# An adaLN transformer block on 8 cores: score products on the 64 partitions of their head group, with two groups' queries transposed at once

## The chip, the cores and the metric

One Trainium2 chip, the kernel on 8 of its cores. Every core computes 128 of the 1024 tokens from its own copy of all inputs; there is no exchange between cores. The time is that of the slowest core in device microseconds.

## What is computed

One block: modulation of x by six vectors made from `c`, attention with 16 heads of 16 in 4 groups (keys and values are shared by the 4 heads of a group, and head n of the reference uses group n mod 4), then a mixture of 8 experts of which each token takes 2.

```python
mod = (silu(c) @ wmod).reshape(1, 6, 1, -1)             # sa, ca, ga, sb, cb, gb
h = layernorm(x) * (1 + ca) + sa
q, k, v = split(h @ Wqkv + bqkv)                        # 256, 64, 64 columns
k, v = tile(k, 4 groups -> 16 heads), tile(v, ...)
prob = softmax(einsum('bqhd,bkhd->bhqk', q, k) / 16)
x = x + ga * (einsum('bhqk,bkhd->bqhd', prob, v) @ Wout + bout)
h = layernorm(x) * (1 + cb) + sb
# router: top 2 of 8; experts: clipped gate and up, gate * sigmoid(1.702 gate) * (up + 1), down
x = x + gb * (mixture of the two experts of h)
```

x is 1024 x 256, all in float32; each expert has 256 x 512 and 256 x 256 weights.

## The kernel before

Each engine has its own program, written out by hand, and semaphores join them. A score is the product of one head's query block (128 tokens of this core) with keys of all 1024 tokens. The products take `F32R` operands, so queries and keys are split in a high part that this format holds exactly and a low part. These parts, the ones and the negated maximum make up four blocks of 16 rows per group, so a group's operand is 64 rows high. `k_op` holds the keys of two groups (a slot) on its 128 partitions; `rows_of(g)` says which half is that of group g. The queries `qx[:, g]` have zeros in the other half, so a product over all 128 rows gives only group g's scores.

The scores are made twice:

- For the maxima: `half_scores(n, half)` (L962) multiplies head n's queries (stationary) with 512 keys into one of three banks, and VectorE reduces it (`half_max`, L696). 16 heads x 2 halves make 32. Their query operand `q_max` is made by `query_rows_for_max(g)` (four transposes, L920) and ScalarE's copy (`query_operand`, L461), for each of 4 groups.
- For the exponentials: after a group's maxima VectorE splits the negated maximum in two columns of `qx` (`split_shift`, L730 to L736). `shift_rows` (L980) transposes the group's four blocks again, ScalarE copies them to `q_exp` (L489), and `unit_scores(u, kt, part)` (L993) makes the scores of 128 keys (stationary) against the queries of up to four heads into one of three other banks. ScalarE takes the exponential (L498). `values` (L1008) multiplies four key tiles' values, 32 columns each, in four column strips of one bank.

TensorE's order is written out. Ahead of the loop stand the first scores of heads 0 to 3 with key and query transposes between them. Then it runs over (group, part): the units (0,0), (0,1), (1,1), (2,1), (3,1), each with 8 key tiles `kt`. In each step it issues the next step's score product and then what `BETWEEN[unit][kt]` lists: `("head", n)` is both halves of head n's maxima, `values`, `shift` (transposes for the exponentials), `norm` (head sums' transposes, `head_rows`, L1018), `gate` (modulation gate products, L1049), `scale`, `residual` (L1031) and `attnT` (L1024). Each of these waits in the order in which it stands; a maximum's product waits until its bank is reduced.

VectorE's order is: three first halves, then for each head what is left of both halves; a split after heads 1, 3, 7, 11 and 15; the head sums of group 0 (`normalise_heads`, L705 to L709) after head 13; later conversions of expert weights (`gu_high_part`, L720).

GpSimd splits the low part of the experts' gate and up weights (L372, parts 0 to 15, two per expert), the gates, then the down weights (L404) and the second layer norm's deviation (L330). Parts 6 to 13 go to `queries`, the memory of `q_max` and `q_exp`, and part 14 and 15 to `keys`. So they wait for score products. The experts' stage begins at about 73 us: per expert a bias product of 40 rows (L1103, `gate_up_bias`), six products of 128 rows (L1131 to L1136), transposes (L1147) and the down products (L1157, L1164).

Of the kernel before, what the change touches and what calls it, by code (L numbers as in the profile page):

```python
# [7 lines left out]
F32 = mybir.dt.float32  # L8
F32R = mybir.dt.float32r
# [6 lines left out]
P = 128  # L16
# [63 lines left out]
def adaln_block(nc, first, x, wmod_a, wmod_b, wqkv, rows, wout, rwt, bgu, bdown, wgu, wdown, out):  # L80

    with ExitStack() as ctx:
# [40 lines left out]
        def w_down(e):  # L123
# [31 lines left out]
        q_max, q_exp = (queries[:, i * G * HPG * P:(i + 1) * G * HPG * P].rearrange("p (g i t) -> p g i t", g=G, t=P)  # L155
                        for i in range(2))
        v_op = sb("v_op", [P, KT, G, VW])
# [27 lines left out]
        size = C * 2 * INNER  # L185
        later = [queries[:, i * size:(i + 1) * size] for i in range(EXPERTS - GU_LOW_FIRST - 1)] + [keys[:, T:T + size]]
        gu_low = [gu_low_own[:, e, :, :] for e in range(GU_LOW_FIRST)] + [m.rearrange("p (c n) -> p c n", c=C) for m in later]
# [75 lines left out]
        def rows_of(g):  # L263

            return (g % 2) * (P // 2)

# [50 lines left out]
        def _(pool):  # L317
# [39 lines left out]
            def gu_low_part(i):  # L357

                e, c = divmod(i, C)
                if i < GU_HIGH_ACT:  # L360
                    pool.wait_ge(gu_hi, i + 1)
                else:
                    pool.wait_ge(gu_hi_dve, i - GU_HIGH_ACT + 1)

                g = i - GU_LOW_FIRST * C
# [58 lines left out]
        def _(act):  # L424
# [27 lines left out]
            def query_high(g):  # L452

                at = rows_of(g)
                nc.scalar.copy(qx[:, g, :, at:at + 2 * HD].rearrange("p i (b d) -> p i b d", d=HD),
                               q_f[:, :].rearrange("p (i g a d) -> p g i a d", g=G, a=1, d=HD)[:, g].to_broadcast(
                                   [P, HPG, 2, HD])).then_inc(q_hi, 1)

            def query_operand(g):
                act.wait_ge(qx_full, g + 1)  # L460
                nc.scalar.copy(q_max[:, g, :, :], ps[:, Q_BANKS[g], :].rearrange("p (i t) -> p i t", t=P)).then_inc(q_ready, 1)  # L461

# [126 lines left out]
        def _(dve):  # L589
# [89 lines left out]
            for g in range(G):  # L679
                at = rows_of(g)  # L680
                dve.wait_ge(q_hi, g + 1)
                nc.vector.tensor_tensor(qx[:, g, :, at + 3 * HD:at + 4 * HD],
                                        q_f[:, :].rearrange("p (i g d) -> p g i d", g=G, d=HD)[:, g, :, :],
                                        qx[:, g, :, at:at + HD].bitcast(F32), ALU.subtract).then_inc(q_lo, 1)
            key_values(1)
# [36 lines left out]
            def split_shift(step, u, part):  # L722

                heads = heads_of(u, part)
                at = rows_of(u) + 2 * HD
                hi, lo = qx[:, u, heads, at:at + 1], qx[:, u, heads, at + 1:at + 2]
                n = slice(HPG * u + heads.start, HPG * u + heads.stop)
# [4 lines left out]

                dve.wait_ge(qx_full, u + 1)
                nc.vector.tensor_copy(hi, minus_max).then_inc(shift_hi, 1)
# [126 lines left out]
        def _(pe):  # L861
# [55 lines left out]

            def query_rows(bank, g):
                for i in range(HPG):
                    last = nc.tensor.transpose(ps[:, bank, i * P:(i + 1) * P], qx[:, g, i, :].bitcast(F32), ident)  # L920
                return last

# [9 lines left out]

            def query_rows_for_max(g):
                pe.wait_ge(q_hi, g + 1)
                pe.wait_ge(q_lo, g + 1)
                query_rows(Q_BANKS[g], g).then_inc(qx_full, 1)

            key_rows(0, 0)

            pe.wait_ge(mod_a_ready, 2)  # L940
            query_rows_for_max(0)
            key_rows(0, 1)
# [5 lines left out]
            def half_scores(n, half):  # L948

                g, i = divmod(n, HPG)  # L950
                at = max_step(n, half)
                pe.wait_ge(k_ready_dve, 1)
                if at:

                    pe.wait_ge(k_ready_act, 1 + half * (1 + g // 2))
                pe.wait_ge(q_ready, g + 1)
# [8 lines left out]
            def head_scores(n):  # L965
                for half in range(HALVES):
                    half_scores(n, half)

# [5 lines left out]
            def shift_rows(u, part):  # L974
# [4 lines left out]
                for i in range(HPG)[heads_of(u, part)]:  # L979
                    last = nc.tensor.transpose(ps[:, 7, i * P:(i + 1) * P], qx[:, u, i, :].bitcast(F32), ident)  # L980
                last.then_inc(misc_full, 1)

            def unit_scores(u, kt, part):

                n, heads = score_step(u, kt, part), heads_of(u, part)
                cols = slice(heads.start * P, heads.stop * P)
                if n == 0:
                    pe.wait_ge(q_ready, G)
# [56 lines left out]
            def gate_chunk(b, c):  # L1045

                pe.wait_ge(q_ready, G)
                at = (0, 3 * D)[b]
# [23 lines left out]
            steps = {"head": head_scores, "values": values, "shift": shift_rows, "norm": head_rows, "attnT": attention_rows,  # L1072
                     "gate": gate_chunk, "scale": mod_b_scales, "residual": residual}
# [113 lines left out]

Q_BANKS = (7, 5, 6, 4)

# [48 lines left out]
```

## Time and profile before

| | us |
|---|---|
| median of 3 runs | 107.62 (105.63 to 108.21) |
| the profiled execution | 106.62 |
| span of its slowest core (core 4) | 104.5 |
| spans of the other cores | 101.4 to 103.4 |
| TensorE, VectorE, ScalarE, GpSimd busy | 86.5, 74.4, 51.2, 56.0 |

The span runs from the first to the last instruction of a core; what lies around it, 2.1 us here, is launch and end. TensorE's busy time is made of instructions whose ends are modelled and overlap, so the steps from start to start say more than the durations.

### The profile page before, as it was taken

The page shows a single profiled execution, that of the slowest core. Times are in us where ns is not written, and L with a number is a line of the kernel's source. Part 1 is how long each engine was busy: PE and PEld are TensorE (multiplying, and loading weights), DVE is VectorE, ACT ScalarE, POOL GpSimd, SP SyncE. Part 2 cuts the span into 40 slices and gives each one's busy share as a digit, 9 for nine tenths or more (in the row PEclk, how much of TensorE's full clock was granted, in tenths as well). Part 3 has the DMA queues.
Part 4 walks back from the last instruction along what each step waited for, and adds up shares of the span by engine and source line. Part 5 has one row for each costly group of instructions (what it writes and reads, how often), then busy time and mean ns, then how long its engine had stood idle before and what let it go on. Part 6 is the DMA issues. An engine that isn't in the chain of part 4 may idle for free.

```text
span 104.5 us, 1675 instructions; the slowest of 8 cores (101.4 to 104.5 us)
## 1 busy us (share of the span) xinstructions
PE 86.5 (83%) x539; PEld 65.1 (62%) x539; DVE 74.4 (71%) x175; ACT 51.2 (49%) x112; POOL 56.0 (54%) x57
## 2 busy tenths in 40 slices
PE   0930999999969599996999999849997899996680
PEld 0920998979859485653545464648784567795670
DVE  0425636899898999799994648754799998639631
ACT  4000305273768589895669899601321344445200
POOL 7021314992005739999996595982059222677200
PEclk9997555799999999999999999999999999999759
DMA  2789979939896008970000000000000000000001
GB/s 58 103 84 320 337 188 350 374 97 345 248 342 207 3 3 207 326 254 22 0 0 0 6 0 0 3 0 0 6 0 0 0 0 0 3 0 0 0 0 50
DMA packets 2648, 10.28 MB, mean 98 GB/s; under 512 B 440, under 2 KB 704, under 8 KB 1744
## 3 DMA queue, kind: packets, MB, share of 16 engines
q1 hardware_dynamic: 2640, 10.18, 33.5%
q8 instruction: 4, 0.07, 0.2%
q14 instruction: 4, 0.03, 0.1%
HBM read 10.05 MB, written 0.13 MB: 97 GB/s over the span
## 4 chain that ended last, share of the span: by engine, by line
PE 54%; DVE 24%; DMA 8%; ACT 6%; issue 4%; SPq 1%; DVEq 0%
DMA w_mod_a<-in_wmod_a 8%; DVE neg_half L696 7%; PE ps L1008 7%; PE ps L993 7%; PE ps L905 5%; PE ps L865 4%; PE ps L1157 3%; PE ps L962 3%; DVE probs L825 3%; PE ps L1103 3%; PE ps L1131 3%; DVE probs L832 2%; PE ps L1018 2%; PE ps L1147 2%; PE ps L980 2%
## 5 line engine op out<-in xcount | busy, mean ns | idle before, releaser
L696 DVE TENSOR_REDUCE neg_half<-ps 128x1 f32<-128x512 f32 x32 | 20.4, 684 | 1.3 <-PE ps L962 1.2
L498 ACT ACTIVATE probs<-ps 128x512 f32<-128x512 f32 (+1 forms) x40 | 19.2, 521 | 3.4 <-PE ps L993 3.0
L993 PE MATMUL ps<-queries,keys 128*128 128x512 f32 (+1 forms) x40 | 15.3, 417 | 0.2 <-ACT probs L498 0.2
L962 PE MATMUL ps<-keys,queries 128*128 128x512 f32 x32 | 11.8, 426 | 1.1 <-DVE neg_half L696 1.1
L372 POOL TENSOR_TENSOR queries<-early,gu_high 128x512 fp32r<-128x512 f32 x8 | 10.8, 1377 | 3.3 <-DVE gu_high L720 3.3
L993 PEld LDWEIGHTS ps<-queries,keys 128*128 128x128 f32 x40 | 7.3, 188 | 6.0 <-issue 2.5
L330 POOL TENSOR_TENSOR rstd<-var_eps,minus_half 128x2 f32<-128x2 f32 (+1 forms) x5 | 3.7, 738 | 13.4 <-DVE var_eps L599 13.4
L372 POOL TENSOR_TENSOR gu_low_own<-gu_first,gu_high 128x512 fp32r<-128x512 f32 x4 | 5.1, 1282 | 10.6 <-ACT gu_high L512 10.6
L871 PE MATMUL ps<-first_sb 128*128 128x128 f32 x46 | 8.0, 334 | 2.9 <-DMA first_sb<-in_first 2.9
L1008 PE MATMUL ps<-probs,v_op 128*32 128x256 f32 x128 | 9.6, 389 | 0.0
L871 PEld LDWEIGHTS ps<-first_sb 128*128 128x128 f32 x46 | 7.5, 247 | 2.9 <-DMA first_sb<-in_first 2.9
L404 POOL TENSOR_TENSOR down_parts<-w_mod_b,down_parts 128x512 fp32r<-128x512 f32 x4 | 5.2, 1331 | 5.0 <-DVE score L809 5.0
L571 ACT CAST gu_low_own<-ps 128x256 fp32r<-128x256 f32 x8 | 3.0, 370 | 8.7 <-PE ps L1147 8.7
L962 PEld LDWEIGHTS ps<-keys,queries 128*128 128x128 f32 x32 | 5.8, 188 | 2.2 <-issue 1.8
L865 PE MATMUL ps<-silu_rep,w_mod_a 128*128 128x1 f32 x16 | 3.5, 351 | 4.3 <-DMA w_mod_a<-in_wmod_a 4.3
L1131 PE MATMUL ps<-gu_high,keys 128*128 128x512 f32 x16 | 6.8, 425 | 0.0
L418 POOL TENSOR_TENSOR gu_low_own<-probs,gu_low_own 128x256 fp32r<-128x256 f32 x4 | 3.2, 796 | 6.7 <-ACT probs L573 6.7
L434 ACT ACTIVATE early<-x_sb,minus_mean,rstd 128x256 f32<-128x256 f32 x4 | 2.4, 602 | 8.8 <-DVE minus_mean L616 8.8
L1157 PE MATMUL ps<-down_parts,gu_low_own 128*128 128x256 f32 x32 | 6.3, 328 | 0.0
L865 PEld LDWEIGHTS ps<-silu_rep,w_mod_a 128*128 128x128 f32 x16 | 3.5, 330 | 4.5 <-issue 4.5
L832 DVE SCALAR_TENSOR_TENSOR probs<-probs,half_score 128x256 f32<-128x256 f32 x8 | 6.0, 753 | 0.3
L404 POOL TENSOR_TENSOR down_parts<-gu_first,down_parts 128x512 fp32r<-128x512 f32 x4 | 5.3, 1347 | 1.2 <-ACT down_parts L535 1.2
(144 smaller groups left out, 201.6 us busy)
## 6 DMA issues: line engine op xcount, KB each, us to landing
early<-in_wgu SPq DMA_DIRECT2D x3, 1024.0 KB, 6.4
x_sb<-in_x SPq DMA_DIRECT2D x4, 256.0 KB, 7.8
w_mod_b<-in_wmod_b SPq DMA_DIRECT2D x1, 1024.0 KB, 10.2
gu_first<-in_wgu SPq DMA_DIRECT2D x1, 1024.0 KB, 12.5
w_mod_b<-in_wdown SPq DMA_DIRECT2D x1, 1024.0 KB, 6.6
gu_first<-in_wdown SPq DMA_DIRECT2D x1, 1024.0 KB, 8.4
w_mod_a<-in_wmod_a SPq DMA_DIRECT2D x1, 512.0 KB, 8.2
w_qkv<-in_wqkv SPq DMA_DIRECT2D x1, 384.0 KB, 7.2
```

The costliest lines, as they stand in the source:

```text
L372: nc.gpsimd.tensor_tensor(gu_low[e][:, c, :], w_gu[e // 2][:, e % 2, c, :], gu_high[:, e, c, :].bitcast(F32), ALU.subtract).then_inc(gu_lo, 1)
L404: nc.gpsimd.tensor_tensor(down_low[:, e % DOWN_BUFS], w_down(e), down_high[:, e % DOWN_BUFS].bitcast(F32), ALU.subtract).then_inc(down_lo, 1)
L498: nc.scalar.activation(probs[:, quad % PROB_BUFS, kt % 4, cols], ps[:, MAX_BANKS + n % SCORE_BANKS, cols], ACT.Exp, scale=1.0 / HD).then_i ...
L696: nc.vector.tensor_reduce(neg_half[:, half, n:n + 1], ps[:, at % MAX_BANKS, :], AXIS_X, ALU.max, negate=True).then_inc(max_done, 1)
L832: nc.vector.scalar_tensor_tensor(act_sb[:, e % 2, :], glu_sb[:, e % 2, :], half_score[:, e:e + 1], up_sb[:, e % 2, :], ALU.mult, ALU.mult) ...
L865: last = nc.tensor.matmul(col, w[:, c, at:at + P], silu_rep[:, c, 0:1], start=(c == 0), stop=(c == C - 1))
L871: nc.tensor.matmul(ps[:, bank, 0:P], ident, ident, start=True, stop=True)
L962: nc.tensor.matmul(ps[:, at % MAX_BANKS, :], q_max[:, g, i, :], k_op[:, g // 2, half * BLK:(half + 1) * BLK], start=True, stop=True).then_ ...
L993: nc.tensor.matmul(ps[:, MAX_BANKS + n % SCORE_BANKS, cols], k_op[:, u // 2, kt * P:(kt + 1) * P], q_exp[:, u, heads, :].rearrange("p i t ...
L1008: last = nc.tensor.matmul(ps[j * VW:(j + 1) * VW, 6, cols], v_op[:, 4 * part + j, u, :], probs[:, quad % PROB_BUFS, j, cols], start=(part ...
L1131: nc.tensor.matmul(ps[:, bank, :], h2_high[:, c, :], gu_high[:, e, c, :], start=False, stop=False)
L1157: nc.tensor.matmul(ps[:, 0, 0:D], actT_high[:, e % 2, c, :], part[:, e % DOWN_BUFS, c, :], start=False, stop=False)
```

## The change

Each score product now uses only the 64 partitions of its group. The other half of a query block is no longer zero but holds the slot's second group, so one set of four transposes makes the maxima's operand for two groups: 8 transposes and 2 copies in place of 16 and 4. `q_max` and `q_exp` become one buffer `q_op` with a slot for two groups; `shift_rows` still transposes four blocks per group, and ScalarE's copy takes only the group's 64 partitions. The halves are given out so that group 0 and 3 lie on rows 0 to 63 and group 1 and 2 on 64 to 127 (the host permutes the key columns of the weights for it). In `BETWEEN` a head's two maxima are now single steps, mostly one behind each unit's score product. GpSimd's parts no longer wait for the maxima; parts 12 to 15 wait for the last score product. VectorE's split for an odd group also waits for the transposes of the group before it.

```diff
-    (0, 0): ((("scale",),), (("head", 4),), (("gate", 0, 1),), (("head", 5),), (("shift", 0, 1), ("gate", 1, 0)), (),
-             (("head", 6),), (("gate", 1, 1),)),
-    (0, 1): ((("head", 7),), (), (), (("head", 8),), (("values", 0, 0),), (("shift", 1, 1), ("head", 9)), (("values", 0, 1),),
-             (("head", 10),)),
-    (1, 1): ((), (), (("head", 11), ("values", 1, 0), ("values", 1, 1)), (("head", 12),),
-             (("shift", 2, 1), ("head", 13), ("norm", 0)), (("values", 2, 0),), (("head", 14),), (("values", 2, 1),)),
-    (2, 1): ((("head", 15),), (("values", 3, 0),), (("values", 3, 1),), (), (("shift", 3, 1),), (("values", 4, 0),), (("norm", 1),),
-             (("values", 4, 1),)),
+    (0, 0): ((("scale",),), (("max", 4, 0),), (("max", 4, 1), ("gate", 0, 1)), (("max", 5, 0),),
+             (("max", 5, 1), ("shift", 0, 1), ("gate", 1, 0)), (("max", 6, 0),), (("max", 6, 1),), (("gate", 1, 1),)),
+    (0, 1): ((("max", 7, 0),), (("max", 7, 1),), (), (("max", 8, 0),), (("max", 8, 1), ("values", 0, 0)),
+             (("max", 9, 0), ("shift", 1, 1)), (("max", 9, 1), ("values", 0, 1)), (("max", 10, 0),)),
+    (1, 1): ((("max", 10, 1),), (("max", 11, 0),), (("max", 11, 1), ("values", 1, 0), ("values", 1, 1)), (("max", 12, 0),),
+             (("max", 12, 1), ("shift", 2, 1), ("norm", 0)), (("max", 13, 0), ("values", 2, 0)), (("max", 13, 1),),
+             (("max", 14, 0), ("values", 2, 1))),
+    (2, 1): ((("max", 14, 1),), (("max", 15, 0), ("values", 3, 0)), (("max", 15, 1), ("values", 3, 1)), (), (("shift", 3, 1),),
+             (("values", 4, 0),), (("norm", 1),), (("values", 4, 1),)),
...
-        qx = sb("qx", [P, G, HPG, P], F32R)
+        qx = sb("qx", [P, SLOTS, HPG, P], F32R)
...
-            return (g % 2) * (P // 2)
+            return (g % 2 ^ g // 2) * (P // 2)
...
-                if 0 <= g < G:
-                    pool.wait_ge(max_full, HALVES * HPG * (g + 1))
-                if G <= g < 2 * G:
-                    pool.wait_ge(score_full, score_step(g - G + 1, 0, 0 if g - G else 1))
-                if g == 2 * G:
+                if i == (EXPERTS - 2) * C:
                     pool.wait_ge(score_full, score_step(G, 0, 0))
...
-            for g in range(1, G):
-                query_operand(g)
+            query_operand(1)
...
-                nc.scalar.copy(q_exp[:, u, heads, :], ps[:, 7, heads.start * P:heads.stop * P].rearrange(
+                rows = group_rows(u)
+                nc.scalar.copy(q_op[rows, u // 2, heads, :], ps[rows, 7, heads.start * P:heads.stop * P].rearrange(
...
+                if u % 2:
+                    dve.wait_ge(misc_full, misc_count(("shift", u - 1, 1)))
...
-                nc.tensor.matmul(ps[:, at % MAX_BANKS, :], q_max[:, g, i, :], k_op[:, g // 2, half * BLK:(half + 1) * BLK],
+                rows = group_rows(g)
+                nc.tensor.matmul(ps[:, at % MAX_BANKS, :], q_op[rows, g // 2, i, :], k_op[rows, g // 2, half * BLK:(half + 1) * BLK],
...
-                nc.tensor.matmul(ps[:, MAX_BANKS + n % SCORE_BANKS, cols], k_op[:, u // 2, kt * P:(kt + 1) * P],
-                                 q_exp[:, u, heads, :].rearrange("p i t -> p (i t)"), start=True, stop=True).then_inc(score_full, 1)
+                nc.tensor.matmul(ps[:, MAX_BANKS + n % SCORE_BANKS, cols], k_op[rows, u // 2, kt * P:(kt + 1) * P],
+                                 q_op[rows, u // 2, heads, :].rearrange("p i t -> p (i t)"), start=True, stop=True).then_inc(score_full, 1)
...
-            query_rows_for_max(1)
+            query_rows(1)
             half_scores(0, 1)
-            query_rows_for_max(2)
             half_scores(1, 1)
-            pe.wait_ge(k_ready_act, 2)
-            query_rows_for_max(3)
             half_scores(2, 1)
             shift_rows(0, 0)
-            head_scores(3)
+            half_scores(3, 0)
+            half_scores(3, 1)
```

## Rows read from the trace of the kernel before

**Rows 1.** Span; busy us of PE, PEld, DVE, ACT, POOL by stretch, clock, DMA.
```profile
span 104.5 us, 1675 instructions; the slowest of 8 cores (101.4 to 104.5 us)
...
26.40:35.20 8.80, 7.76 (x50) 6.51 (x50) 8.03 (x17) 6.46 (x15) 2.52 (x2) 1.00 0.72 231
35.20:48.20 13.00, 11.41 (x74) 7.39 (x74) 12.11 (x25) 10.62 (x26) 10.45 (x9) 1.00 0.54 163
56.10:65.60 9.50, 9.50 (x91) 4.86 (x90) 5.39 (x13) 8.54 (x18) 7.30 (x6) 1.00 0.01 2
```

**Rows 2.** The chain that ended last: start us, us, what.
```profile
26.87 3.40 DVE neg_half L696 x5
...
40.51 0.38 PE ps L993
...
43.79 0.24 PE ps L962
...
48.31 0.64 PE ps L980 x4
...
50.51 0.57 PE ps L1008 x8
...
61.69 0.43 PE ps L1031 x2
...
67.67 1.32 DVE attn L709
```

**Rows 3.** TensorE in order of time, first scores and last shift: start us, us, instruction.
```profile
26.37 0.47 PE L962 MATMUL ps<-keys,queries 128*128 128x512 f32 x1
...
27.03 0.48 PE L962 MATMUL ps<-keys,queries 128*128 128x512 f32 x1
...
28.37 0.48 PE L962 MATMUL ps<-keys,queries 128*128 128x512 f32 x1
...
55.97 0.60 PE L980 MATMUL ps<-first_sb,qx 128*128 128x128 f32 x4
```

**Rows 4.** TensorE in order of time in the experts' stage.
```profile
84.33 0.44 PE L1147 MATMUL ps<-first_sb,probs 128*128 128x128 f32 x2
84.70 0.49 PE L1103 MATMUL ps<-b_gu,pick 40*128 40x512 f32 x1
85.12 0.50 PE L1131 MATMUL ps<-gu_high,keys 128*128 128x512 f32 x1
85.46 0.40 PE L1132 MATMUL ps<-queries,keys 128*128 128x512 f32 x1
85.69 0.40 PE L1131 MATMUL ps<-gu_high,keys 128*128 128x512 f32 x1
...
87.33 0.38 PE L1147 MATMUL ps<-first_sb,probs 128*128 128x128 f32 x2
...
88.40 0.39 PE L1132 MATMUL ps<-queries,keys 128*128 128x512 f32 x1
```

**Rows 5.** VectorE in order of time.
```profile
33.83 1.22 DVE L734 CAST qx<-neg_max 128x2 fp32r<-128x2 f32 x1
...
35.23 5.05 DVE L696 TENSOR_REDUCE neg_half<-ps 128x1 f32<-128x512 f32 x8
...
48.08 2.47 DVE L696 TENSOR_REDUCE neg_half<-ps 128x1 f32<-128x512 f32 x4
...
51.15 1.05 DVE L709 TENSOR_TENSOR attn<-summed,rden 128x64 f32<-128x64 f32 x1
52.13 2.63 DVE L696 TENSOR_REDUCE neg_half<-ps 128x1 f32<-128x512 f32 x4
...
55.20 0.17 DVE L736 TENSOR_TENSOR qx<-neg_max,qx 128x4 fp32r<-128x4 f32 x1
```

**Rows 6.** GpSimd in order of time.
```profile
52.08 2.58 POOL L372 TENSOR_TENSOR queries<-early,gu_high 128x512 fp32r<-128x512 f32 x2
...
66.20 2.69 POOL L372 TENSOR_TENSOR keys<-early,gu_high 128x512 fp32r<-128x512 f32 x2
```

More of the change, by code:

```diff
@@ L151, in adaln_block @@
         q_f = sb("q_f", [P, D])
-        qx = sb("qx", [P, G, HPG, P], F32R)
+        qx = sb("qx", [P, SLOTS, HPG, P], F32R)
         queries = sb("queries", [P, 2 * G * HPG * P], F32R)
-        q_max, q_exp = (queries[:, i * G * HPG * P:(i + 1) * G * HPG * P].rearrange("p (g i t) -> p g i t", g=G, t=P)
-                        for i in range(2))
+        q_op = queries[:, 0:SLOTS * HPG * P].rearrange("p (s i t) -> p s i t", s=SLOTS, t=P)
         v_op = sb("v_op", [P, KT, G, VW])
@@ L185, in adaln_block @@
         size = C * 2 * INNER
-        later = [queries[:, i * size:(i + 1) * size] for i in range(EXPERTS - GU_LOW_FIRST - 1)] + [keys[:, T:T + size]]
+        later = [queries[:, i * size:(i + 1) * size] for i in (1, 2, 3, 0)] + [keys[:, T:T + size]]
         gu_low = [gu_low_own[:, e, :, :] for e in range(GU_LOW_FIRST)] + [m.rearrange("p (c n) -> p c n", c=C) for m in later]
@@ L263, in rows_of, with group_rows @@
         def rows_of(g):
-            return (g % 2) * (P // 2)
+            return (g % 2 ^ g // 2) * (P // 2)
+        def group_rows(g):
+            return slice(rows_of(g), rows_of(g) + P // 2)
         block = ctx.enter_context(nc.Block())
@@ L454, in query_high, with query_operand @@
                 at = rows_of(g)
-                nc.scalar.copy(qx[:, g, :, at:at + 2 * HD].rearrange("p i (b d) -> p i b d", d=HD),
+                nc.scalar.copy(qx[:, g // 2, :, at:at + 2 * HD].rearrange("p i (b d) -> p i b d", d=HD),
                                q_f[:, :].rearrange("p (i g a d) -> p g i a d", g=G, a=1, d=HD)[:, g].to_broadcast(
                                    [P, HPG, 2, HD])).then_inc(q_hi, 1)
-            def query_operand(g):
-                act.wait_ge(qx_full, g + 1)
-                nc.scalar.copy(q_max[:, g, :, :], ps[:, Q_BANKS[g], :].rearrange("p (i t) -> p i t", t=P)).then_inc(q_ready, 1)
+            def query_operand(slot):
+                act.wait_ge(qx_full, slot + 1)
+                nc.scalar.copy(q_op[:, slot, :, :], ps[:, Q_BANKS[slot], :].rearrange("p (i t) -> p i t", t=P)).then_inc(q_ready, 1)
             def key_operand(half, slot):
@@ L725, in split_shift @@
                 at = rows_of(u) + 2 * HD
-                hi, lo = qx[:, u, heads, at:at + 1], qx[:, u, heads, at + 1:at + 2]
+                hi, lo = (qx[:, u // 2, heads, at + i:at + i + 1] for i in range(2))
                 n = slice(HPG * u + heads.start, HPG * u + heads.stop)
@@ L916, in key_rows, with query_rows @@
                 last.then_inc(kx_full, 1)
-            def query_rows(bank, g):
+            def query_rows(slot):
+                pe.wait_ge(q_hi, 2 * slot + 2)
+                pe.wait_ge(q_lo, 2 * slot + 2)
                 for i in range(HPG):
-                    last = nc.tensor.transpose(ps[:, bank, i * P:(i + 1) * P], qx[:, g, i, :].bitcast(F32), ident)
-                return last
+                    last = nc.tensor.transpose(ps[:, Q_BANKS[slot], i * P:(i + 1) * P], qx[:, slot, i, :].bitcast(F32), ident)
+                last.then_inc(qx_full, 1)
             transpose_half(0)
@@ L955, in half_scores @@
                     pe.wait_ge(k_ready_act, 1 + half * (1 + g // 2))
-                pe.wait_ge(q_ready, g + 1)
+                pe.wait_ge(q_ready, g // 2 + 1)
                 if at >= MAX_BANKS:
@@ L979, in shift_rows @@
                 for i in range(HPG)[heads_of(u, part)]:
-                    last = nc.tensor.transpose(ps[:, 7, i * P:(i + 1) * P], qx[:, u, i, :].bitcast(F32), ident)
+                    last = nc.tensor.transpose(ps[:, 7, i * P:(i + 1) * P], qx[:, u // 2, i, :].bitcast(F32), ident)
                 last.then_inc(misc_full, 1)
@@ L986, in unit_scores @@
                 cols = slice(heads.start * P, heads.stop * P)
+                rows = group_rows(u)
                 if n == 0:
-                    pe.wait_ge(q_ready, G)
+                    pe.wait_ge(q_ready, SLOTS)
                 if kt == 0:
@@ L1045, in gate_chunk @@
             def gate_chunk(b, c):
-                pe.wait_ge(q_ready, G)
+                pe.wait_ge(q_ready, SLOTS)
                 at = (0, 3 * D)[b]
@@ L1061, in _ @@
             pe.wait_ge(v_ready, 2)
-            query_rows_for_max(1)
+            query_rows(1)
             half_scores(0, 1)
-            query_rows_for_max(2)
             half_scores(1, 1)
-            pe.wait_ge(k_ready_act, 2)
-            query_rows_for_max(3)
             half_scores(2, 1)
             shift_rows(0, 0)
-            head_scores(3)
+            half_scores(3, 0)
+            half_scores(3, 1)
             gate_chunk(0, 0)
-            steps = {"head": head_scores, "values": values, "shift": shift_rows, "norm": head_rows, "attnT": attention_rows,
+            steps = {"max": half_scores, "values": values, "shift": shift_rows, "norm": head_rows, "attnT": attention_rows,
                      "gate": gate_chunk, "scale": mod_b_scales, "residual": residual}
@@ L1184, in _ @@
             down(EXPERTS - 1)
-Q_BANKS = (7, 5, 6, 4)
+Q_BANKS = (7, 5)
 K_BANKS = ((0, 1), (4, 3))
@@ L1214 @@
     wdown = np.asarray(L0_ffn_down_proj).reshape(EXPERTS, IC, P, D).transpose(2, 0, 1, 3)
+    order = np.concatenate([np.arange(D)] + [D + g * HD + np.arange(HD) for g in (0, 1, 3, 2)] + [D + KV + np.arange(KV)])
+    wqkv, bqkv = np.asarray(L0_attn_Wqkv)[:, order], np.asarray(L0_attn_bqkv)[order]
     shared = {
@@ L1218 @@
         "wmod_b": np.ascontiguousarray(wmod[:, :, 2 * D:]),
-        "wqkv": by_partition(L0_attn_Wqkv),
-        "rows": np.concatenate([np.asarray(L0_attn_bqkv), np.asarray(L0_attn_bout), np.asarray(L0_ffn_router_bias)]),
+        "wqkv": by_partition(wqkv),
+        "rows": np.concatenate([bqkv, np.asarray(L0_attn_bout), np.asarray(L0_ffn_router_bias)]),
         "wout": by_partition(wout),
```

16 lines of the change are left out of this document (4 added, 12 removed).

## The prediction

> **What bounds the kernel now.** I read three views in this order: the busy time by stretch, the chain that ended last, and the order of time on each engine.
>
> The span is 104.5 us, in an execution of 106.62 us [rows 1]. What the change touches lies from 26.4 to 65.6 us. I cut this at the waits of the chain. From 26.4 to 48.2 VectorE is busy 20.1 of 21.8 us; TensorE 19.2; ScalarE 17.1. From 56.1 to 65.6 TensorE is busy all of 9.5 us, with ScalarE at 8.5 [rows 1]. The chain says the same [rows 2]. It opens with five reductions (26.87, 3.40 us), waits at 48.17 for the reductions and splits of group 2, and from the transposes at 48.31 and 49.61 on it is TensorE alone until 65.56 (no wait in between). So time lost on VectorE before 48.2 counts in full, and so does time lost on TensorE after 49.6. After 65.6 a short tail follows, in which one multiply of VectorE takes 1.32 us.
>
> **What row halves cost and give.** The change makes each score product use 64 rows of the array, while the transposes, gate products and the residual product stay at 128 rows and the value products at 32 columns. In the old kernel scores, transposes and gates all have one shape. The start shows it [rows 3]: score to score, with four transposes between them, 0.66 us (26.37 to 27.03). That is 0.23 us for a score product (the steady pitch of 85.46 to 85.69, [rows 4]) and 0.11 for a transpose. No switch is paid.
>
> The price of a switch has its row too. In the expert stage the bias product L1103 has 40 rows and lies between transposes and products of 128 [rows 4]. Two transposes start at 84.33, the bias product at 84.70, the next product at 85.12 and the one after it at 85.46: 1.13 us. Without a switch it would be 2 x 0.11 + 2 x 0.23 = 0.68. There and back therefore costs 0.45 us; the same sum for the expert after it (87.33 to 88.40) gives 0.39. I take 0.42, some 0.2 each way. The Trainium skill, page "TensorEngine Tiling (Array Packing)", section Tiling Modes, says that changing the tiling mode (not only the tile) drains the engine. By that rule the price is real for every neighbour of another shape; the trace agrees with 0.39 to 0.45 us for 40 rows against 128. It does not show 64 rows, so the bounds are 0 and 0.45; I stay near the top, since 40 rows are the nearest case.
>
> The gain: an exponentials' score product and a maximum's in the other half may run side by side. No row of before shows two row halves at once. The value products show it for columns: eight passes of 32 columns in 0.57 us [rows 2], where two passes of the residual product at full width take 0.43 (61.69). So a pair costs between 0.23 and 0.46 us; I take 0.25, by the value products. The same skill's page "TensorE: Matmul & The Clock Gate", Part 3, says that products in distinct row groups run concurrently. By its rule a pair would take hardly more than one product, which is what I took from the rows.
>
> **The first scores (26.4 to 35.2).** In the old order four transposes stand between any two of the first six scores, so TensorE feeds VectorE every 0.67 us, hardly slower than its own pitch of 0.63 (eight reductions in 5.05 us, [rows 5]). Removed: 8 of the 12 query transposes ahead of 29.7 us and two ScalarE copies; both lay beside the reductions, so they give nothing unless reductions were waiting. Three sets of transposes stay between the first four scores, each now with a switch there and back: 3 x 0.42 = 1.26 us. The fourth score (half 1 of head 0), at 28.37 before, comes at 29.63. Its reduction starts 0.50 us later as the first did (26.37 to 26.87), at 30.13; two reductions end at 30.13 + 0.63 + 0.68 = 31.44. Before they ended at 30.27. **+1.15 us**; without a price for the switch it would be -0.1. Behind the split wait the transposes, ScalarE's copy, its conversion of weights and with that GpSimd's first subtraction, beside which one step of VectorE's split takes 1.22 us until 35.05 [rows 5]. That whole knot shifts along.
>
> **The middle (35.2 to 48.2).** Eight reductions run back to back; then the chain goes through ScalarE and TensorE to head 10's reductions. Part of it by the new order, from the score of 40.51: pair 0.40, values 0.57, pair 0.42, shift 0.44 + 0.20, pair 0.42, values 0.57, score 0.33 = 3.35, so head 10's first maximum is issued at 43.86, against 43.79 before [rows 2]. Scale and gate products get switches too (0.42 each), but ScalarE's exponentials cover them; if not, 0.3 us. **0**, with -0.2 to +0.3 as ends.
>
> **48.2 to 56.1: the maxima come later.** Times here are in the old clock. Old: with the shift at 48.31 both maxima of head 12 and 13 are already queued, so VectorE runs 48.08 to 50.55 without a gap, then the head sums (their multiply takes 1.05 us at 51.15 and ends as GpSimd's subtractions of 52.08 begin, [rows 5, 6]), then four more, and the last split ends at 55.37. TensorE comes to these transposes at 55.97 [rows 3], so 0.6 us to spare. New: head 13 is split over steps 5 and 6. Its first half is issued behind the head transposes at 50.2, reduced from 50.7 to 51.35; the second at 51.2, reduced from 51.7 to 52.35. VectorE idles 1.35 + 0.35 us. The head sums come to their multiply 0.6 us later (as from 50.55 to 51.15), at 52.95; there it meets GpSimd's subtraction of 52.08 (two of them in 2.58, [rows 6]), which both engines' shift leaves in place, and is done at 53.45. Four reductions (2.63) and the split (0.6): 56.68, the transposes at 56.8 instead of 55.97. **+0.85 us** (from +0.4 without the stall to +1.6 with a full one). TensorE meanwhile saves four separate maxima, 4 x 0.23 = 0.92 us, minus one switch; all of it ends in this wait, so a pair that isn't concurrent costs little here.
>
> **56.1 to 65.6: TensorE alone.** No maximum is left, so nothing pairs up. New switches: out of the shift transposes 0.2; around the head sums of group 1, around the residual product, around the head sums of group 2, 3 x 0.42. Values already paid theirs. **+1.45 us**; ends 0 and 1.6. ScalarE's 8.5 of 9.5 us busy does not hide it, since each score has to wait for its turn.
>
> **The tail.** GpSimd now does parts 12 to 15 only behind the last score product, where before part 12 came earlier and part 15 ended at 68.89 [rows 6]. Part 12 moves into a gap in which GpSimd had waited for VectorE's conversion of part 13; that wait is as before, so parts 13 to 15 and the deviation behind them stay where they were, and so does the multiply of 67.67 that ends at 68.99 with them (1.32 us, [rows 2]). **0**, with -0.5 to +0.1 as ends, since this stall is near the length of one part (1.35 us) already and another alignment can hardly make it longer.
>
> **Sum.** 1.15 + 0 + 0.85 + 1.45 + 0 = +3.45 us. The profiled execution of 106.62 becomes 110.1. Its time is 1.0 under the median of the runs shown (107.62; they spread from 105.63 to 108.21). On the median: **111.1 us**, 3.2% slower.
>
> **The rivals.**
>
> *Half a price.* The rows of L1103 come from a dense place. Where TensorE has waits of its own, a switch may overlap them. With 0.2 per excursion: +0.55, 0, +0.65, +0.7 = +1.9, so 109.5. For it: before 48.2 TensorE is busy less than VectorE [rows 1]. Against: the last stretch has no waits.
>
> *No price (the other side: not slower).* One mechanism: products of 64 rows follow those of 128 without a loss, in the score and transpose sequence at the start and in the last stretch. Then -0.1 at the start and nothing in the last stretch. What is left is the later order of head 13, which VectorE's 0.6 us to spare covers in part: +0.65. 108.2. It decides once an excursion costs under 0.1 us. If the two long stalls of VectorE (1.22 us at 33.83, 1.32 at 67.67, each for an operation of 0.2 like the one at 55.20, [rows 2, 5]) went as well, 2.1 less: 106.1. With the shorter stall of the head sums gone too it would be under 105.5. For it: no row shows 64 against 128. Against: [rows 4].
>
> *The halves don't run side by side.* Each pair costs 0.46. Three pairs from 40.5 to 44 lie on the chain (+0.7); those from 50 to 55 are mostly in the wait (+0.2). 112.0. For it: no row shows row halves together. Against: the columns do.
>
> **How the numbers follow.** Forecast 0.55, half a price 0.22, no price 0.12, not side by side 0.11. Slower by over 2% (about what a measurement of this kernel can tell from no change) begins at 109.8: most of the forecast (0.47), the last rival (0.11), a little of the half price (0.05): 0.63. Faster by over 2% is under 105.5: the no-price case with the stalls gone, 0.06. The rest, 0.31, is within 2%. The range reaches down through half a price to no price with part of a stall gone, 107.3, and up past the case without pairs, 112.6. The forecast's own range is 109.8 to 112.2.
>
> **What would show it.** Score to score at the start 1.08 us instead of 0.66; the reduction of head 1's second half ending 1.2 us after 30.27. Maxima of head 12 and 13 with gaps of VectorE over 1 us between them, and a wait of the group 3 shift transposes for L736's successor. Score products beside the head transposes of group 1 and 2 with 0.2 us more before and behind them, and this stretch 1.4 us longer. Pairs starting under 0.05 us apart. The prediction is wrong if 64 rows next to 128 cost nothing, if the maxima of head 13 reach VectorE early, or if GpSimd's stalls of VectorE move by more than a microsecond.

## The result, and the profile after

| | before | after |
|---|---|---|
| median of the runs | 107.19 us (4 runs) | 118.31 us (4 runs, 117.97 to 118.78) |
| profiled execution | 106.62 us | 117.97 us |
| span of its slowest core | 104.5 us | 116.2 us (the others 109.0 to 116.0) |
| mean granted TensorE clock by core | 0.93 to 1.00 | 0.85 to 0.92 |

The ratio is 1.1173 (95% interval 1.1104 to 1.1241): 11.7% slower, where I had forecast 3.2%. The range ended at 112.6. The ratio compares only fast executions, in which neither die lagged and the time was near the kernel's fastest, so it is not the quotient of the two medians.

The line numbers of the changed kernel are a few lower: the maxima's products are L961, the exponentials' L989, the shift transposes L975, the gate products L1045, the values L1004, the head sums' transposes L1014, the reductions L695.

Busy time by stretch of the slowest core (core 2), cut at the waits of its chain; the columns are those of [rows 1]:

```profile
25.00:31.50 6.50, 4.89 (x26) 2.94 (x25) 5.15 (x12) 2.48 (x5) 0.00 (x0) 0.98 0.86 290
31.50:45.60 14.10, 14.03 (x43) 7.95 (x42) 7.20 (x14) 7.18 (x19) 5.60 (x5) 0.50 0.10 25
45.60:58.50 12.90, 12.21 (x54) 5.71 (x54) 8.61 (x16) 7.25 (x16) 12.49 (x12) 0.50 0.36 145
58.50:65.20 6.70, 5.92 (x30) 2.62 (x30) 3.00 (x6) 2.86 (x5) 1.17 (x1) 0.50 0.00 0
68.70:79.60 10.90, 10.90 (x90) 4.94 (x91) 5.80 (x15) 8.23 (x17) 7.38 (x6) 1.00 0.01 2
```

The column that [rows 1] had at 1.00 throughout is what changed. From 31.5 to 65.2 us the granted clock is 0.50, which is 1.2 instead of 2.4 GHz. In these 33.7 us TensorE is busy 32.2, and VectorE, which had set the pace here, is busy about half of the time and waits. The waits of VectorE from 26 to 70 us say for whom:

```profile
DVE neg_half L695 <- PE ps L961: 13.7, 17, 2.6
DVE scale_b L751 <- PE ps L866: 2.1, 1, 2.1
```

Before, the reductions waited 1.2 us for these products in all. TensorE in order of time, first at full and then at half clock:

```profile
25.42 0.50 PE L961 MATMUL ps<-keys,queries 64*128 64x512 f32 x1
25.85 0.66 PE L916 MATMUL ps<-first_sb,early 128*128 128x128 f32 x4
26.44 0.50 PE L961 MATMUL ps<-keys,queries 64*128 64x512 f32 x1
...
28.48 0.96 PE L961 MATMUL ps<-keys,queries 64*128 64x512 f32 x3
31.04 0.49 PE L975 MATMUL ps<-first_sb,qx 128*128 128x128 f32 x2 [1.61 <-DVE qx L737]
31.46 1.22 PE L961 MATMUL ps<-keys,queries 64*128 64x512 f32 x2
32.61 1.22 PE L1045 MATMUL ps<-w_mod_b,silu_rep 128*128 128x256 f32 x2
...
63.15 0.79 PE L989 MATMUL ps<-queries,keys 64*128 64x512 f32 x1
63.15 0.79 PE L961 MATMUL ps<-keys,queries 64*128 64x512 f32 x1
```

Score to score at the start is 1.02 us, against 0.66 in [rows 3]. Before the clock fell TensorE had run score products of half the rows with a switch on either side, had issued the last of them by about 29 us and had then stood still for 1.61 us until the split of group 0 came. The wait is not needed for the fall: on core 3 the clock fell at about 27.9 us, ahead of the wait (1.21 us up to 31.83), when TensorE had been busy 3.69 of 3.80 us; core 1 did the same at 28.2.

```profile
24.00:27.80 3.80, 3.69 (x25) 2.69 (x23) 3.02 (x7) 2.38 (x5) 0.00 (x0) 1.00 1.00 282
27.80:31.80 4.00, 2.81 (x8) 1.54 (x8) 2.59 (x7) 0.98 (x2) 0.00 (x0) 0.51 0.93 295
...
31.83 0.66 PE L975 MATMUL ps<-first_sb,qx 128*128 128x128 f32 x2 [1.21 <-DVE qx L737]
```

The pair at 63.15 starts in one moment, so opposite halves do run side by side.

Where the 11.7 us of span came from, by the distances between the same points: the first score comes 0.95 us earlier (25.42 instead of 26.37), the shift transposes of group 0 at the same time as before (31.04, 31.00 before). From there to the shift transposes of group 3 it is 37.6 us (68.67) instead of 25.0 (55.97, [rows 3]): +12.7. The stretch in which TensorE is alone is 10.9 us instead of 9.5 [rows 1]: +1.4. The rest, -2.4, is behind it:

```profile
68.67 0.63 PE ps L975 x4
...
78.07 1.48 PE ps L1004 x24
...
81.65 0.35 DVE attn L708
```

The multiply that had been held for 1.32 us [rows 2] takes 0.35, and the core shown before had 3.4 us of half clock near its end (an estimate of what that cost: 1.3 us), which this one had not. These are two different cores, 4 and 2. The first score comes anywhere between 24.45 and 26.45 us on the eight cores before and between 24.31 and 25.92 after, so the 0.95 us is mostly a difference between the cores shown.

The step from the shift transposes of group 0 to those of group 3 is the better measure of the clock: before it is 25.0 us on every core, after it depends on how much of it lies at half clock. Cores 1 and 7, with 13.5 and 13.7 us at half clock, need 6.6 us more; cores 0, 5 and 6, with 23.9, need 10.4 to 10.6 more; core 2, with all 34.1 us from 31.3 on, needs 12.7. A straight line through the eight cores gives 0.30 us for each us at half clock and 2.8 us more at none. That is an estimate, and no core was seen at none; by it some 10 of core 2's 12.7 us are the clock.

### The profile page after: what moved, and what is told of

It is laid out like the page before. It is cut to its first block, busy times and chain, and to the rows that moved or that the text cites. A ratio compares the mean times of both kernels' runs of the same rounds, so it can differ in the third digit from the quotient of the medians.

```text
span 116.2 us, 1647 instructions; the slowest of 8 cores (109.0 to 116.2 us)
## 1 busy us (share of the span) xinstructions
PE 98.7 (85%) x531; PEld 64.9 (56%) x531; DVE 72.3 (62%) x175; ACT 50.6 (44%) x110; POOL 55.1 (47%) x57
## 4 chain that ended last, share of the span: by engine, by line
PE 61%; DVE 22%; DMA 7%; issue 3%; ACT 3%; SPq 1%; DVEq 0%
PE ps L989 10%; DMA w_mod_a<-in_wmod_a 7%; PE ps L1004 6%; PE ps L961 6%; PE ps L866 5%; DVE neg_half L695 4%; PE ps L1045 4%; PE ps L975 3%; PE ps L1014 3%; DVE probs L826 2%; PE ps L1097 2%; PE ps L1125 2%; PE ps L906 2%; PE ps L1151 2%; DVE probs L833 2%
## 5 line engine op out<-in xcount | busy, mean ns | idle before, releaser
L695 DVE TENSOR_REDUCE neg_half<-ps 128x1 f32<-128x512 f32 x32 | 21.1, 687 | 13.7 <-PE ps L961 13.7
L497 ACT ACTIVATE probs<-ps 128x512 f32<-128x512 f32 (+1 forms) x40 | 19.3, 513 | 13.3 <-PE ps L989 12.7
L989 PE MATMUL ps<-queries,keys 64*128 64x512 f32 (+1 forms) x40 | 19.0, 536 | 0.3 <-ACT probs L497 0.3
L961 PE MATMUL ps<-keys,queries 64*128 64x512 f32 x32 | 18.6, 640 | 0.0
L989 PEld LDWEIGHTS ps<-queries,keys 64*128 64x128 f32 x40 | 9.1, 261 | 12.1 <-issue 6.1
L1004 PE MATMUL ps<-probs,v_op 128*32 128x256 f32 x128 | 12.2, 481 | 0.0
L961 PEld LDWEIGHTS ps<-keys,queries 64*128 64x128 f32 x32 | 7.7, 272 | 1.1 <-issue 0.7
L1004 PEld LDWEIGHTS ps<-probs,v_op 128*32 128x32 f32 x128 | 3.2, 122 | 5.6 <-issue 3.1
L975 PE MATMUL ps<-first_sb,qx 128*128 128x128 f32 x16 | 4.0, 382 | 2.5 <-DVE qx L737 2.5
```

Source lines behind the costliest of these rows:

```text
L497: nc.scalar.activation(probs[:, quad % PROB_BUFS, kt % 4, cols], ps[:, MAX_BANKS + n % SCORE_BANKS, cols], ACT.Exp, scale=1.0 / HD).then_i ...
L695: nc.vector.tensor_reduce(neg_half[:, half, n:n + 1], ps[:, at % MAX_BANKS, :], AXIS_X, ALU.max, negate=True).then_inc(max_done, 1)
L961: nc.tensor.matmul(ps[:, at % MAX_BANKS, :], q_op[rows, g // 2, i, :], k_op[rows, g // 2, half * BLK:(half + 1) * BLK], start=True, stop=T ...
L1004: last = nc.tensor.matmul(ps[j * VW:(j + 1) * VW, 6, cols], v_op[:, 4 * part + j, u, :], probs[:, quad % PROB_BUFS, j, cols], start=(part ...
```

## The experiments

I had two theories. A: score products on 64 rows, with the switches of shape around them, leave TensorE too little to do, and its clock falls. B: the new order and the transposes for two groups make waits, and these lower the clock or cost the time themselves.

**The rows without the rest of the change.** The kernel before with both kinds of score products cut to their 64 rows; no change of order, halves, transposes or buffers. This also puts a switch of shape wherever a score product stands next to a transpose.

```diff
+                rows = slice(rows_of(g), rows_of(g) + P // 2)
-                nc.tensor.matmul(ps[:, at % MAX_BANKS, :], q_max[:, g, i, :], k_op[:, g // 2, half * BLK:(half + 1) * BLK],
+                nc.tensor.matmul(ps[:, at % MAX_BANKS, :], q_max[rows, g, i, :], k_op[rows, g // 2, half * BLK:(half + 1) * BLK],
```

(and the same in `unit_scores`)

> The kernel before with nothing changed but that both kinds of score products take the 64 rows of their group; the result is the same. Theory A (the 64 rows lower the granted TensorE clock in the score stage): the clock is at half in part of 26 to 66 us on nearly every core, mean clock 0.82 to 0.93, and the time is most of the way to the changed kernel, 114 to 119 us. Theory B (the new order and the transposes that serve two groups cost the time, the clock falls from waits that they make): clock near 1.00, time 109 to 111 us, by the switches alone.

130.2 us, ratio 1.233 (1.221 to 1.244). Theory A, and more than the whole change: the rest of the change gains back 12 us. It does not yet part the rows from the switches.

```profile
core 0: 125.8 us, clock 0.756
...
core 3: 127.2 us, clock 0.785
core 4: 108.0 us, clock 0.921
core 5: 107.2 us, clock 0.968
```

The program is the same on every core and still one takes 107.2 us and another 127.2. The difference goes with the clock: core 5 is at half clock in the score stage only from 36.0 to 39.4 us, core 1 (107.7 us) never in it, and core 3 from 36.2 to 90.8.

**The order alone.** The kernel before with the new `BETWEEN`, products of 128 rows.

> The kernel before with only the new BETWEEN, each head's two maxima as single steps; products stay at 128 rows. Theory A (rows): clock near 1.00, time 107.2 to 108.5 us, at most the +0.65 us of the late last split. Theory B (order): clock falls below 0.95 and the time is over 111 us.

109.61 us, ratio 1.022 (1.012 to 1.031): between the two. On core 2 VectorE waits for head 13 as foreseen, and longer:

```profile
49.09 1.27 DVE L697 TENSOR_REDUCE neg_half<-ps 128x1 f32<-128x512 f32 x2
52.62 0.69 DVE L697 TENSOR_REDUCE neg_half<-ps 128x1 f32<-128x512 f32 x1 [2.26 <-PE ps L963]
54.52 0.69 DVE L697 TENSOR_REDUCE neg_half<-ps 128x1 f32<-128x512 f32 x1 [1.21 <-PE ps L963]
```

In the same place TensorE waits 1.13 and 0.68 us, and the clock is at half for about 3.4 us on five of eight cores. So the order costs 1.2 to 3.1% by itself, with no product on 64 rows.

**The products by themselves.** Unused products of 128x512 behind the projection, in blocks.

```diff
+            def product(rows, bank):
+                nc.tensor.matmul(ps[:, bank, :], k_op[rows, 0, 0:P], k_op[rows, 0, 0:BLK], start=True, stop=True)
```

> The kernel before with 404 extra products of 128x512 F32R behind the projection, in this order: 24 of 128 rows, 60 of 64 rows in one half, 48 of 128, 60 pairs that alternate the halves and two banks, 48 of 128, 20 times one of 128 and one of 64, 24 of 128. They only add time and are not used. Theory A: the granted clock falls to half within the 60 products of one half, stays up or comes back in the pairs. Theory B: it stays at 1.00 throughout, as the engine is never idle. Pitch in both: 0.23 us for 128 rows, 0.23 for 64 rows in one half at full clock, 0.12 each in pairs if halves run side by side (0.23 if not), 0.42 more per there and back in the alternation of shapes.

Windows inside the block of one half, of the pairs, and of the alternation of 128 and 64 rows, on core 6:

```profile
78.00:89.00 11.00, 11.00 (x50) 8.87 (x50) 0.00 (x0) 0.00 (x0) 0.00 (x0) 1.00 0.00 0
103.00:113.00 10.00, 10.00 (x90) 8.24 (x88) 0.00 (x0) 0.00 (x0) 0.00 (x0) 1.00 0.01 2
129.00:141.00 12.00, 12.00 (x29) 5.17 (x28) 0.00 (x0) 0.00 (x0) 0.00 (x0) 1.00 0.00 0
```

One half: 50 products in 11 us, 0.22 us each, like 128 rows. Pairs: 90 in 10 us, 0.11 each, so two halves really take the time of one. The alternation: 0.425 us each, which is 0.40 per there and back (2 x 0.425 - 2 x 0.226). My three prices hold. But the clock stays at 1.00 in all blocks on all cores: this expectation of theory A was wrong. Dense products on 64 rows keep the full clock, and so did the alternation, with a switch at every one of its 40 products for 17 us.

**Rows at equal order and timing.** So I put weaker sequences side by side: one product of 512 columns, then 2, 4 or 6 of 2 columns, once with 128 and once with 64 rows.

```diff
+                    for _ in range((0, 0, 34, 0, 22, 0, 16)[few]):
+                        product(rows, BLK, 2)
+                        for _ in range(few):
+                            product(rows, 2, 1)
```

> The kernel before with extra unused products behind the projection. Six blocks of about 15 us, each behind 48 dense products of 128 rows: a product of 512 columns and then 2, 4 or 6 products of 2 columns, over and over; the first three blocks with 128 rows, the last three with 64 rows, so within a block there is no switch of shape and the order of instructions is the same. Theory A (rows count for the clock): at least one block of 64 rows falls to half clock whose counterpart of 128 rows keeps the full one. Theory A' (only how long the array stands without columns counts, as by emptying at switches): both series fall, or keep the clock, at the same places.

The blocks with 4 and 6 fall to half clock with either number of rows. The ones with 2 differ; core 0, a stretch of the block of 128 rows (80.8 to 95.8 us) and one of the block of 64 (179.4 to 204.0):

```profile
82.00:94.00 12.00, 12.00 (x81) 10.86 (x81) 0.00 (x0) 0.00 (x0) 0.00 (x0) 1.00 0.00 0
...
190.00:195.00 5.00, 5.00 (x19) 4.40 (x19) 0.00 (x0) 0.00 (x0) 0.00 (x0) 0.50 0.00 0
```

So it was on all eight cores: of the six blocks only the first kept the clock, and the block of 64 rows with 2 fell 4.1 to 5.4 us after its start. Within a block there is no switch and no wait, and as long as the clock was full both ran at the same pace, 0.453 us from one 512-column product to the next. So at this one density the rows of the product went with the clock. One thing is left open: the blocks of 64 rows all came after those of 128, and behind blocks that had fallen (both blocks with 2 stand behind 48 dense products, but the one of 64 rows had been back at full clock for only 8.2 to 9.6 us). The other order was not run.

**Switches at full rows.** A 2-column product of 64 rows ahead of each maximum's product, which keeps its 128 rows; then the same with 128 rows as a control.

```diff
+                nc.tensor.matmul(ps[:, at % MAX_BANKS, 0:2], q_max[0:P // 2, g, i, :], k_op[0:P // 2, g // 2, half * BLK:half * BLK + 2],
+                                 start=True, stop=True)
```

> The kernel before with a product of 64 rows and 2 columns ahead of each of the 32 products for the maxima, into columns that the full product then overwrites; the result is the same. All real products keep 128 rows, but there is a switch of shape there and back for each. Theory A1 (rows of the real products lower the clock): clock near 1.00, the time longer by up to 32 x 0.5 = 16 us of switches where TensorE is bound, some 112 to 122 us. Theory A2 (the emptying of the array at each switch lowers the clock): clock at half in part of the score stage, as in the changed kernel, on most cores, and over 118 us.

> Control for the one with a 2-column product of 64 rows ahead of each maximum's product: here the added products have 128 rows, so the same 32 instructions are added and no switch of shape. If the switches were what cost 11 us at full clock and lowered the clock on 6 cores there: clock near 1.00 and 107.5 to 110 us here. If the extra instructions did it: clock at half in part of the stage on several cores and over 115 us.

126.34 us against 108.34, one execution each: the 32 added instructions cost about 2 us (the kernel before took 106.09 on the control's chip), and the switches far more. Spans and clocks with switches:

```profile
core 3: 113.4 us, clock 1.000
core 4: 114.0 us, clock 1.000
core 5: 120.2 us, clock 0.929
```

Cores 3 and 4 kept the clock. Against the same cores of the control (102.2 and 106.4 us) that is 7.6 to 11.2 us for 32 switches there and back, 0.24 to 0.35 us each. On the six other cores the clock fell as well, for 14 to 24 us in the score stage, and the span is another 6 to 10 us longer. So with all real products on 128 rows the clock falls too. It need not be the switches themselves: all cores but core 6 kept the clock up to 55 us, and the falls at 56 to 61 us come behind a wait of TensorE for a split that had grown to 1.7 us (0.4 to 0.5 in the control at this place). Cores 3 and 4 had the same wait and kept the clock. What is shown is that the 32 switches in this kernel are enough, by themselves or through the longer waits that they make.

**One kind at a time.** Only the exponentials' products on 64 rows, then only the maxima's.

> The kernel before with only the exponentials' score products on 64 rows; the maxima stay at 128, so the shape switches between neighbouring score products too. Theory A: clock falls on most cores as with both (mean 0.8 to 0.95), 115 to 130 us. If the maxima's products alone are to blame for the fall: clock near 1.00 and 109 to 113 us.

> The kernel before with only the maxima's score products on 64 rows. Theory A: these lie in 26 to 55 us only, so the stretch of the last group keeps its switches out; clock falls on some cores, 110 to 125 us. If the exponentials' products are to blame: clock near 1.00, 109 to 111 us.

130.15 and 126.37 us, one execution each. Six of eight cores have 14 to 44 us at half clock from the score stage on in the first, five of eight 31 to 41 us in the second. There two of the five, cores 4 and 5, were below full clock from before the score stage, and cores 4 to 7 show a granted clock of 0.81 in the experts' stage, so the 126.37 holds something else as well. Cores 0, 1 and 2 are free of that and fell all the same. So neither kind is to blame alone; either suffices, and each also puts a switch between neighbouring score products.

**Filling the waits.** The changed kernel with unused products in the waits for the split maxima.

```diff
+                keep_warm(7, {(0, 0): 12, (2, 1): 10, (3, 1): 6}.get((u, part), 0))
                 pe.wait_ge(shift_lo, u + 1 + (part if u == 0 else 1))
```

> The changed kernel with unused 128x128 products into the free bank ahead of three of the waits for the split maxima: 12 for group 0, 10 for group 2, 6 for group 3 (about 0.11 us each), so that TensorE does not stand still there (1.6, 1.5 and 0.7 us before). Theory C (the clock falls because TensorE stands still in these waits): mean clock back to over 0.97 and the time 110.5 to 112.5 us, near the sum of my prediction. Theory A (the score products of 64 rows and their switches are too little work by themselves): the clock still falls to half in 28 to 45 us on most cores and the time stays at 115 us or more.

118.35 us as the median of six (five between 117.34 and 119.23, one of 127.02), no gain by the slowest core. But the cores part:

```profile
core 0: 107.3 us, clock 0.964
...
core 2: 114.5 us, clock 0.911
...
core 5: 106.6 us, clock 0.964
core 6: 116.4 us, clock 0.865
```

Core 2 lost the clock at 36 us, for about 20 us, though TensorE had been busy 9.92 of the 10 us ahead of it:

```profile
26.00:36.00 10.00, 9.92 (x61) 7.01 (x60) 7.65 (x16) 4.15 (x11) 2.55 (x2) 1.00 0.41 141
36.00:55.00 19.00, 18.48 (x74) 9.11 (x74) 12.51 (x22) 11.28 (x27) 15.04 (x13) 0.51 0.31 112
```

So theory C (standing still in the waits) does not carry it alone. Cores 0 and 5 kept the full clock from the scores to the end. They bound what the change costs apart from the clock: 106.6 us on core 5, against 103.0 for this core in the profile of before and 103.4 and 103.8 in two executions of it on the same chip as the fillers, so +2.8 to +3.6. The filler took longer than I had counted (0.12 us for each of two passes) and held up the shifts by up to 2.7 us in all, so the change by itself is somewhere between 0.1 and 3.6.

**What brings 130 down to 118.** First the new order together with the 64 rows, in the old layout; then the changed kernel with the halves given out as before.

> The kernel before with both the new order and the 64 rows, but still 16 query transposes ahead of the maxima, 4 operand copies and two operand buffers: what is missing to the changed kernel is only that transposes serve two groups, and the order of the halves. 64 rows alone gave 130 us, all of the change 118. If the pairing of opposite halves by the new order is what recovers it: 117 to 120 us. If the 8 fewer transposes do: 126 to 131 us.

```diff
-            return (g % 2 ^ g // 2) * (P // 2)
+            return (g % 2) * (P // 2)
-    order = np.concatenate([np.arange(D)] + [D + g * HD + np.arange(HD) for g in (0, 1, 3, 2)] + [D + KV + np.arange(KV)])
+    order = np.concatenate([np.arange(D)] + [D + g * HD + np.arange(HD) for g in (0, 1, 2, 3)] + [D + KV + np.arange(KV)])
```

> The changed kernel with the halves given out as before (groups 0 and 2 on rows 0 to 63, groups 1 and 3 above), all else as in the change. Then the maxima of heads 7 to 10 and 12 to 15 more often stand beside exponentials' products of their own half and cannot run with them. If that pairing is what keeps the changed kernel at 118 us where the 64 rows alone gave 130: 122 us or more. If the 8 fewer transposes are: 117 to 120 us.

129.57 us (125.78 and 133.36 in two runs) and 129.50 (129.38 and 129.62). In the second everything is as in the change but the halves of groups 2 and 3, and it loses 11 us: the order of the halves is worth all that lies between 130 and 118, and the 8 fewer transposes nothing that shows (the first kernel's two runs lie 7.6 us apart). The clock went with it (0.76 to 0.87 by core instead of 0.85 to 0.92). That it works through the pairs is the natural reading. By the order in `BETWEEN`, the maxima of heads 8, 9, 12 and 13 stand beside exponentials on their own rows with the old halves, 8 products, and with the new ones those of heads 10 and 11, 4 products. The traces agree: in the change 14 to 16 of the 32 maxima start within 0.06 us of an exponentials' product, in the kernel with the old halves 11 or 12. Four pairs save 1 us at full clock and 2 at half (an estimate from 0.23 us each), so most of the 11 is the clock; why the clock follows so few pairs is not shown.

**A stall of VectorE, taken away.** In the kernel before, ScalarE's first two conversions moved, so that GpSimd does not subtract while VectorE splits the maxima of group 0.

```diff
-HIGH_AT = {(0, 0, 0): (1,), (0, 0, 4): (2,), (0, 0, 7): (3,),
+HIGH_AT = {(0, 0, 2): (0,), (0, 0, 4): (1, 2), (0, 0, 7): (3,),
...
-            gu_high_part(0)
```

> The kernel before with ScalarE's conversions of the experts' parts 0 and 1 moved from around the first exponential to behind the third and the fifth, so that GpSimd's first two subtractions do not run while VectorE splits the maxima of group 0 (0.73 and 1.22 us there instead of 0.16 each). If that stall lies on the chain as the profile says: 1.0 to 1.6 us less, ratio 0.985 to 0.99. If something else then ends last (ScalarE's chain of exponentials from 37 us on): ratio 0.995 to 1.005.

Ratio 0.997 (0.993 to 1.001). The stall is gone, 0.16 and 0.17 us instead of 0.73 and 1.22 [rows 5]:

```profile
34.07 0.16 DVE L729 TENSOR_TENSOR neg_max<-neg_half 128x2 f32<-128x2 f32 x1
34.27 0.17 DVE L733 CAST qx<-neg_max 128x2 fp32r<-128x2 f32 x1
```

and the chain that ended last now runs past VectorE there, over ScalarE's exponentials and the moved conversions:

```profile
34.76 0.38 ACT probs L498
35.14 0.51 ACT gu_high L512
35.65 0.63 ACT probs L498 x2
36.28 1.02 ACT gu_high L512 x2
```

It is no version worth having, but it says how much a stretch is worth that the chain names: 1.6 us off it brought 0.3 at best guess, and perhaps nothing (the interval reaches 1.001), as ScalarE was right behind, with the moved conversions now on the chain themselves.

## Why the prediction was wrong

It forecast the direction (slower, 0.63), but most of the loss came by a mechanism that it did not have. What failed is a term that the sum put at nothing.

**The failed step** is the one that sizes the two stretches from 31 to 56 us with durations at full clock ("The middle: 0" and "the maxima come later: +0.85"). From the first shift transposes to the last they came out at +12.7 on core 2. I read 1.00 in the clock column of [rows 1] and took it as given for the new kernel. There the granted clock was 0.50 from 31.5 to 65.2 us, and by the line through the eight cores some 10 of the 12.7 us are that (an estimate); the other 2 to 3 are still more than the 0.85 of the sum. No rival had the clock either. The runs that replace the step: the old kernel with its score products on 64 rows took 23% longer, the one with 32 added switches lost the clock on six of eight cores, and at equal order and pace 64 rows fell where 128 did not. So the change of shape of the score products lowers the clock. How much of it is the rows, how much the switches and the waits behind them, stays open, and so does why the clock stays down for tens of us in an engine that is busy all the time.

The other steps, one by one:

- *A switch costs 0.42 there and back.* 0.36 at the start (1.02 - 0.66), 0.40 in the alternation, 0.24 to 0.35 as a mean over 32 (kernel and control ran on different chips). A little high. The Trainium skill's rule from the page "TensorEngine Tiling (Array Packing)", Tiling Modes, that a change of mode drains the engine, agrees with 0.40 us here, for 64 rows too.
- *The first scores, +1.15.* From the first score to the second reduction of the second halves: 4.88 us (25.42 to 30.30) instead of 3.90 (26.37 to 30.27), +1.0. The transposes behind it came at the same time as before only because the scores of this core began 0.95 us earlier than those of the core shown before.
- *A pair costs 0.25.* 0.22 in dense pairs (0.11 each), and pairs start together in the kernel. The Trainium skill, page "TensorE: Matmul & The Clock Gate", Part 3, says that products in distinct row groups run at the same time, and these rows agree with it.
- *Head 13 comes late.* Right in place and too small: gaps of 2.26 and 1.21 us of VectorE instead of 1.35 and 0.35 on a core of the order-only kernel, and +2.4 us for it instead of the 0.65 that the no-price rival gave it. Part of this may be the clock again, which was at half from 50.6 to 54.1 us on this core.
- *TensorE alone, +1.45.* 10.9 instead of 9.5 us: +1.4, at full clock.
- *The tail, 0.* -1.0, since the multiply was not held up this time. I had said -0.5 at best.
- *Not side by side* as a rival is refuted by the pairs. *No price* is refuted by the switches. *Half a price* would fit 0.24 but not 0.36 to 0.40.

Without the clock the sum of +3.45 is not refuted, but not confirmed either: core 5 with the fillers, at full clock, leaves room for 0.1 to 3.6 us.

## What to carry to other kernels

A TensorE change that uses fewer rows, or that puts products of another shape between the others, is first to be asked what it does to the granted clock. Full clock before is no promise after: here losing it cost about 10 us (the estimate above) where all counted terms were 3. Look at the clock by core and stretch as the first thing: here one program took 107 us on one core and 127 on another, and the clock went with it. And when row halves are used, try how they are given out: here four more neighbours on opposite halves went with 11 us, far more than the 0.23 us that each pair saves.

## What I had not expected of the hardware

- The granted clock can go with the rows in use: one product of 512 columns and two of 2 columns, over and over, kept 2.4 GHz with 128 rows for 15 us and fell to 1.2 with 64, on eight of eight cores, in one execution and one order of the blocks. Products of 64 rows without gaps (0.22 us apart) kept it for 13 us.
- It can stay down for long in a busy engine: 33.7 us on core 2 of the changed kernel at over 90% busy, and 51 to 55 us on three cores of the kernel before with its score products on 64 rows.
- The same program at the same time ends in different courses on the cores, from 0.968 to 0.756 mean clock in one execution. What decides between them I did not settle. The first fall in the score stage comes between 27.9 and 32.9 us on the cores of the changed kernel, and between 33.7 and 37.1 on seven cores of the one with 64 rows, of which the eighth has none.
- Mean rates: 0.22 us for a 512-column product on 64 or 128 rows, 0.11 in pairs of halves, 0.425 when the shape alternates.
